# Loop head of TensorE on slot 0, a new order table, and the bf16 parts of q and k written once and loaded with repeated sources

**Profile.** The page is one execution under the profiler, slowest core; times in us unless marked ns, Lnnn a source line. Parts: engine busy times, 40 slices in busy tenths (PEclk is TensorE's granted clock), DMA queues, the critical chain, the costliest instruction groups (busy, mean ns, idle before and its releaser), DMA issues. The chain is left out here.

```text
span 4133.9 us, 93569 instructions
## 1 busy us (share of the span) xinstructions
PE 3785.2 (92%) x27456; PEld 1433.7 (35%) x27456; DVE 3183.6 (77%) x6141; ACT 2796.2 (68%) x5155; POOL 1036.9 (25%) x1419
## 2 busy tenths in 40 slices
PE   4899999999999999999999999985698998988988
PEld 2233333333333333333333333322233433333333
DVE  5888788787887877878778788872687787777865
ACT  0677777777777777777767777773465765666656
POOL 3212213122131221312213123001333333342330
PEclk7899999999999999999999999997799999999998
DMA  6243333333333334323343234302333323333321
GB/s 183 66 106 81 104 96 99 99 81 110 101 97 90 81 110 110 98 80 81 110 113 96 81 79 117 80 1 71 101 107 106 107 95 108 101 108 105 106 93 50
DMA packets 279037, 393.67 MB, mean 95 GB/s; under 512 B 49794, under 2 KB 200834, under 8 KB 278658
## 3 DMA queue, kind: packets, MB, share of 16 engines
q1 hardware_dynamic: 278658, 388.78, 33.8%
HBM read 217.72 MB, written 170.97 MB: 94 GB/s over the span
## 5 line engine op out<-in xcount | busy, mean ns | idle before, releaser
L894 DVE TENSOR_REDUCE cross_mxp<-cross_bank 128x1 f32<-128x512 f32 (+1 forms) x3328 | 2006.6, 664 | 461.4 <-PE cross_bank L591 449.0
L766 ACT ACTIVATE cross_prob<-cross_bank 128x512 f32<-128x512 f32 (+1 forms) x3328 | 1723.1, 610 | 461.3 <-PE cross_bank L650 450.5
L650 PE MATMUL cross_bank<-cross_qst,cross_kst 64*128 64x512 bf16 (+1 forms) x6656 | 918.4, 379 | 7.8 <-ACT cross_prob L766 3.9
L713 PE MATMUL cross_heads<-cross_prob,cross_vp 128*32 128x512 f32 x6656 | 870.6, 605 | 0.2 <-ACT cross_prob L766 0.2
L894 DVE TENSOR_REDUCE expert_mxp<-expert_bank 128x1 f32<-128x512 f32 x1024 | 639.7, 684 | 189.3 <-PE expert_bank L591 183.2
L766 ACT ACTIVATE expert_prob<-expert_bank 128x512 f32<-128x512 f32 x1024 | 535.5, 604 | 331.8 <-PE expert_bank L650 327.4
L591 PE MATMUL cross_bank<-cross_kst,cross_qst 64*128 64x512 bf16 (+1 forms) x4096 | 598.4, 338 | 44.1 <-DVE cross_mxp L894 16.3
L650 PEld LDWEIGHTS cross_bank<-cross_qst,cross_kst 64*128 64x128 bf16 (+1 forms) x6656 | 288.7, 96 | 517.0 <-DVE cross_mxp L894 170.4
L1064 POOL COPY cross_vp<-cross_vs 128x208 f32<-128x208 f32 x256 | 81.8, 365 | 1364.8 <-DVE cross_vs L912 976.6
L591 PEld LDWEIGHTS cross_bank<-cross_kst,cross_qst 64*128 64x128 bf16 x4096 | 170.7, 94 | 726.6 <-DVE cross_mxp L894 377.5
L591 PE MATMUL expert_bank<-expert_kst,expert_qst 64*128 64x512 bf16 x1024 | 198.5, 404 | 136.9 <-DMA expert_kst<-expert_k 125.4
(11 more groups left out here) (166 smaller groups left out, 3180.5 us busy)
## 6 DMA issues: line engine op xcount, KB each, us to landing
cross_k<-cross_parts SPq DMA_DIRECT2D x288, 256.0 KB
cross_kst<-cross_k SPq DMA_DIRECT2D x128, 400.2 KB, 6.4
cross_cT<-in_ctxT SPq DMA_DIRECT2D x16, 1601.0 KB, 8.9
cross_kst<-cross_k SPq DMA_DIRECT2D x128, 200.1 KB, 6.6
cross_q<-cross_parts SPq DMA_DIRECT2D x96, 256.0 KB
expert_q<-expert_parts SPq DMA_DIRECT2D x96, 256.0 KB
expert_k<-expert_parts SPq DMA_DIRECT2D x96, 256.0 KB
cross_qst<-cross_q SPq DMA_DIRECT2D x128, 128.0 KB, 3.1
```

The lines of the kernel that those rows point to most:

```text
L650: mm = pe.matmul(psum[banks[e]][0:KR[kt], :], kst[r, g, hp, half, 128 * kt:128 * kt + KR[kt]], qst[r, g, hp, half, :], start=(half == 0), ...
L713: mm = pe.matmul(heads[32 * j:32 * j + 32, :], vp[g % 2][0:KR[kt], kt, VW * j:VW * j + 32], prob[s % NPROB][0:KR[kt], hp, e, :], start=(kt ...
L766: act.activation(prob[s % NPROB][0:KR[kt], hp, e, :], psum[banks[e]][0:KR[kt], :], ACT.Exp)\
L894: dve.tensor_reduce(out, seen, AX.X, ALU.max).then_inc(ring_free, 1)
```

**Starting point.**

| what | value |
|---|---|
| median time | 4126.0 us (4125.23 to 4130.8, 3 runs) |
| profiled execution | 4135.64 us, its span 4133.9 us |
| granted TensorE clock, mean | 0.952 |
| TensorE (PE) busy | 3785.2 us, 92% |
| VectorE (DVE) busy | 3183.6 us, 77% |
| ScalarE (ACT) busy | 2796.2 us, 68% |
| GpSimd (POOL) busy | 1036.9 us, 25% |
| HBM read, written | 217.72 MB, 170.97 MB |

**Task.**

```python
x = x + tanh(g_xattn) * xattn(layernorm(x), ctx, ctx)      # 16 batches, T 512, C 256, 16 heads of 16, 1601 keys
x = x + tanh(g_ffn) * ffn(layernorm(x))

def xattn(query, key, value):
    q, k, v = heads(query @ Wq.T + bq) / 4, heads(key @ Wk.T + bk), heads(value @ Wv.T + bv)
    return merge(softmax(q @ k.T) @ v) @ Wo.T + bo

def ffn(h):                  # self attention; q, k, v, o projections with low-rank experts
    gates, idx = softmax(top2(relu(h.mean(1) @ gw1.T + gb1) @ gw2.T + gb2))
    # W = Wm + sum over the two experts of gate * U diag(S) V
    q, k, v = W_q h, W_k h, W_v h
    return W_o merge(softmax(q @ k.T) @ v) + b
```

**Modification.** TensorE's loops begin on slot 0 of a block of instructions. `ORDER` has new tables for both stages (lengths and operations are the same, places and banks differ). The six terms come in another order. Each of the three parts is written once to DRAM (three writes where there were six), and the stack loads read a part twice where two terms need it: ten loads per group where there were eight. The stacks have the same shape and the same six terms.

```diff
--- before.py
+++ after.py
@@ -49,13 +49,17 @@
 QSCALE = float(D) ** -0.5
 
 
-TERMS = [(0, 0), (0, 1), (1, 0), (1, 1), (0, 2), (2, 0)]
+
+
+TERMS = [(1, 1), (1, 0), (0, 1), (0, 0), (2, 0), (0, 2)]
+KEPT_Q, KEPT_K = [1, 2, 0], [1, 0, 2]
+PARTS = 3
 
 
 
 FIRST = 4
 HALF_ROWS = [64, 35]
-FILL_DMAS = 8
+FILL_DMAS = 10
 NPROB = 4
 
 
@@ -68,23 +72,23 @@
 
 ORDER = {
     True: """
-        q2 x15 s03 x64 p p x63 h x40 s51 o2 q6 x45 s10 s32 s46 x15 p s13 s02 x54 p s31 x05 x64 a2 a3 s01 s25 x36
-        p x03 s21 s46 x50 p x21 s43 x56 k0 x23 s45 s16 x02 p s45 x03 s16 p x52 s34 s01 s56 r x32 p p x31 x40 s52
-        p s63 x15 x42 M0 k6 s31 x25 s04 p x23 s61 x05 k4 x32 x06 s15 k4 x35 x02 s16 p s45 x31 s06 p x32 s40 x15
-        p h s62 s43 s01 x56 p x25 s43 x06 p s41 s25 s03 x64 p x26 s15 s04 x23 p x56 s20 x43 k1 x50 x46 s23 p s51
-        x43 r s20 p x35 x64 s21 k0 x31 s65 x42 p s06 x31 s45 p x32 x01 s64 p s63 x52 s04 p x61 x25 x30 k4 M6 O1
-        o2 x34 s05 s16 p x05 s32 s14 s06 p t p x04 s21 x63 v5 x21 x40 s63 v5 x34 h s21 x60 p p s54 x61 x23 v0 X1
-        X5 x24 s36 x10 p s32 x45 s16 p x20 s13 s54 p x06 s23 s15 s40 p r x12 x36 M5 o4 v1 s32 s06 s54 x13 p s21
-        s60 x35 p x42 s31 x65 p x32 s04 s16 p s04 x15 s32 p x60 s13 x45 v2 x30 x15 s46 p p x23 s04 s15 x26 v3
-        x40 h s21 s56 p x21 s40 x53 p s41 x26 s05 v3 x21 s46 x05 p s24 s36 s10 x52 p s34 s65 x12 O0 x65 s23 x41
-        p s06 s32 x54 p x60 r s35 s14 s26 p s10 s53 x24 p x16 s02 o4 M3 v1 x60 s45 x21 p x36 s04 x52 p p x01 x34
-        s56
+        x62 x51 q3 x20 s54 x61 q3 x20 s54 s16 s23 x50 p p x61 x02 h s34 k5 x14 s06 x32 p s01 s46 x53 p x10 s42
+        x63 p x10 s52 s46 p x53 s12 x04 k6 x03 s12 s45 x60 p r s13 s26 s54 x01 p x02 s36 x15 p x20 s46 s31 p x52
+        s04 x36 p p x15 s23 x40 M6 o1 k2 x40 x53 s61 k2 x45 s06 s13 x24 p x52 s60 s34 s15 x26 p x32 s40 s61 x35
+        p h x43 s20 x65 p x14 s30 x26 p s15 s04 x32 p x63 s51 x04 k2 x30 s45 s16 x23 p x04 s51 r s32 s06 x45 p
+        a1 x23 s40 s65 x21 p s20 x34 x16 M5 k2 a1 s03 s45 x26 p x21 s03 x64 p s15 x23 s60 p x52 x16 s43 k0 o2
+        s45 s31 x06 p x20 s34 t s65 s12 x03 p p s45 x26 s10 p x54 x62 s31 h v0 s31 x52 s64 p s50 x31 x64 p p x32
+        s16 x45 p s01 x63 s42 v5 s43 x10 x26 O5 s10 s24 s36 x15 r p s15 s04 x23 p x25 s16 x30 M4 O2 X0 x53 s61
+        x24 p s06 s15 s23 x40 p p x50 s23 x61 v4 X0 o2 s13 s40 s56 x21 p x23 s40 x15 p x23 s60 s41 p x50 s62 s43
+        x15 p x21 s60 x43 v5 h v2 o3 v4 x25 s60 x13 p x64 s20 s15 p x62 x30 s14 p x15 s62 x34 p s06 s51 x32 p
+        s46 x50 s21 p x46 r s53 s20 s14 x65 p p x02 s36 s15 x40 v3 M6 x24 s51 x30 p p x65 s34 x21 v0 s56 s42 s13
+        x05 p s04
     """,
     False: """
-        x40 p p x53 h s62 s14 o0 w5 x23 s16 w0 s54 x21 s63 a0 q5 t x40 x26 r q1 k3 x40 s61 x25 k3 a0 x61 s42 x53
-        M0 w6 x45 s12 p x60 s34 x15 p x02 r s64 s13 p s60 s14 x35 p x02 x61 h M3 O4 s25 x06 x31 p p x62 s05 x43
-        o1 O6 s20 s43 x51 p p r x31 h s04 x62 v5 x40 s31 M6 o2 v3 s50 x41 X2 X3 x65 s04 x12 w3 H5 s40 s16 l5 p
-        s20 s13 s46 p p s31 x40 s26 p h x13 g2 s54 s06 c s21 r p p x54 s03 o2 M1 x65
+        p p x13 x54 s02 w6 w1 h s20 x35 o4 q6 x23 s50 x41 p x25 s63 s40 q1 r s46 x50 s23 p x45 x12 x60 k3 M5 t
+        k4 x12 s03 p x65 s40 p h x31 s24 s50 x63 w2 s16 r s45 s03 x21 p p s64 x53 x20 a1 a6 o5 s31 x46 M2 x30 p
+        p x65 x14 x32 h O0 O5 r s61 s24 s30 o6 v5 M1 x36 x40 v2 X3 x61 x45 X0 w2 H0 s31 l6 s04 s53 p s02 s45 s31
+        p p x20 x54 s13 p h g2 s61 s30 c s52 x46 p x14 s30 s56 s21 r p x04 x35 o6 M2
     """,
 }
 EARLY = {True: 8, False: 2}
@@ -398,7 +402,8 @@
         def over_batches(engine, body):
 
             body(0)
-            with nc.Fori(1, B - 2, engines=[engine.engine], hint_back_edge=True) as b:
+            head = {engine.engine: 0} if engine is nc.tensor else None
+            with nc.Fori(1, B - 2, engines=[engine.engine], hint_back_edge=True, head_slot=head) as b:
                 body(b)
             body(B - 2)
             body(B - 1)
@@ -413,7 +418,7 @@
             buffer = (c + 1) % 2
             here = len([x for x in range(-1, c + 1) if (x + 1) % 2 == buffer])
             per_batch = len([x for x in range(-1, NC) if (x + 1) % 2 == buffer])
-            return buffer, here * len(TERMS) * 16, per_batch * len(TERMS) * 16
+            return buffer, here * PARTS * 16, per_batch * PARTS * 16
 
         def split_parts(eng, past, b, c, number):
 
@@ -423,7 +428,7 @@
             n = b * st.splits + 4 * (c + 1)
 
             if c >= 1 or not (isinstance(b, int) and b == 0):
-                eng.wait_ge(parts_out[buffer], b * per_batch + here - len(TERMS) * 16)
+                eng.wait_ge(parts_out[buffer], b * per_batch + here - PARTS * 16)
                 eng.sem_inc(past, 1)
 
             eng.wait_ge(tile_done, number(made) + 1)
@@ -469,16 +474,13 @@
                 buffer = (c + 1) % 2
                 width = T if c < 0 else CW[c]
                 cols = slice(0, T) if c < 0 else slice(512 * c, 512 * c + CW[c])
-                which = 0 if c < 0 else 1
-                dst = qd if c < 0 else kd
+                dst, kept = (qd, KEPT_Q) if c < 0 else (kd, KEPT_K)
                 for part, step in ((0, 1), (1, 3), (2, 4)):
 
                     sp.wait_ge(split, b * st.splits + 4 * (c + 1) + step)
                     sp.sem_inc(sp_past, 1)
-                    for s, term in enumerate(TERMS):
-                        if term[which] == part:
-                            sp.dma_start(dst[:, s, :, :, cols], parts[buffer][:, part, :, 0:width])\
-                                .then_inc(parts_out[buffer], 16)
+                    sp.dma_start(dst[:, kept.index(part), :, :, cols], parts[buffer][:, part, :, 0:width])\
+                        .then_inc(parts_out[buffer], 16)
 
             def parts_in_dram(b):
 
@@ -498,14 +500,18 @@
 
                 if not (isinstance(b, int) and b == 0):
                     sp.wait_ge(tile_full, last_score(b, g) + 1)
-                for stack, src in ((qst, qd), (kst, kd)):
-                    for e in range(2):
-                        sp.dma_start(stack[64 * e:64 * e + 64, g, :, 0, :],
-                                     src[2 * g + e, 0:FIRST].rearrange("s d h n -> (s d) h n"))\
+                for e in range(2):
+                    r, q, k = 64 * e, qd[2 * g + e], kd[2 * g + e]
+                    for i, part in ((0, TERMS[0][0]), (32, TERMS[2][0])):
+                        sp.dma_start(qst[r + i:r + i + 32, g, :, 0, :],
+                                     q[KEPT_Q.index(part)].unsqueeze(0).broadcast_to([2, D, 2, T]))\
                             .then_inc(fill_done[g], 16)
-                        sp.dma_start(stack[64 * e:64 * e + 32, g, :, 1, :],
-                                     src[2 * g + e, FIRST:].rearrange("s d h n -> (s d) h n"))\
-                            .then_inc(fill_done[g], 16)
+                    sp.dma_start(qst[r:r + 32, g, :, 1, :], q[1:3].rearrange("s d h n -> (s d) h n"))\
+                        .then_inc(fill_done[g], 16)
+                    sp.dma_start(kst[r:r + 64, g, :, 0, :], k[0:2].unsqueeze(0).broadcast_to([2, 2, D, 2, st.keys]))\
+                        .then_inc(fill_done[g], 16)
+                    sp.dma_start(kst[r:r + 32, g, :, 1, :], k[1:3].rearrange("s d h n -> (s d) h n"))\
+                        .then_inc(fill_done[g], 16)
 
             def last_score(b, g):
 
@@ -1154,7 +1160,7 @@
 def flamingo_layer(nc, x, ctxT, wx, we, y, out):
 
     def parts(name, n):
-        return nc.dram_tensor(name, (2 * G, len(TERMS), D, 2, n), BF16, kind="Internal").ap()
+        return nc.dram_tensor(name, (2 * G, PARTS, D, 2, n), BF16, kind="Internal").ap()
 
     with ExitStack() as sems:
         run_stage(nc, Stage(True), sems, x, y, ctxT, wx, (parts("cross_q", T), parts("cross_k", KEYS)), "cross")
```

**Forecast.** The prediction took TensorE, busy 92% of the span, as the bound: 4126 - 55 - 100 = 3971, a few us less in the two prologues, giving 3968 us, range 3915 to 4045.

**Effect.** The kernel now needs 2.6% more time.

| | median | range | ratio to before, 95% interval |
|---|---|---|---|
| before, same sessions | 4127.38 us | 4125.23 to 4130.8 | |
| changed kernel | 4235.59 us | 4234.17 to 4238.91 | 1.0263 [1.0245, 1.0280] |

The account below looks back on a forecast made before the run.

Parts of the forecast that it names:

- the loop head: Back edge of TensorE's cross loop: a head on slot 0 removes most of 67 us over twelve back edges, counted as -55.
- the expert stage's wait under the new table: Before the expert stage's maxima: about 8.6 us more TensorE work cuts the 8.03 us wait to about 1, counted as -100.
- nothing for the cross stage: Cross stage: halved writes do nothing, since TensorE waits for no load in the steady state.
- the price of the new loads: Expert stage's way over GpSimd and DRAM: ten loads per group instead of eight, 0.6 us an issue, add 1.2 us.
- The rival case of the prediction: Cross stage: TensorE waits 5 us more for VectorE's maxima in 16 batches, head and expert wait unchanged; about 4150 us, slower 0.03.
- Halved writes: One write per part instead of two: an estimated 1 us off the expert stage's way, nothing for the cross stage.

**Why the prediction was wrong.**

The prediction summed three terms: 55 us less for the loop head, 100 us less for the expert stage's wait under the new table, and nothing for the cross stage, where TensorE waited for no stack load in the steady state. It gave 3968 us; the kernel takes 4235.6 us.

**The main cause.** The step that failed is the price of the new loads. The prediction priced them by their number: ten issues of 0.6 us instead of eight, 1.2 us more on the way. But six of the ten have a source whose outermost dimension is the repeat of 2, and such a load goes over few DMA engines. It reports its landing 3 times where a plain load reports 16 times, and in the middle of one of TensorE's waits for the stacks the DMA engines were 13% busy, the work of two of 16, with two packets under way at a time. It lands late, and the loads behind it on the queue are held up: the plain k load issued next took 3.3 us to issue (median) instead of 0.6 us. So the ten loads of the first cross group took 19.4 us to issue in one batch, and TensorE waited 154.4 us for cross stacks over the kernel, where it had waited 10.3 us. With each repeated load made as two plain loads, and everything else of the change kept, the kernel took 3972.6 us and the cross wait was 7.5 us. The new cross table is not the cause: with the new writes and loads on the old tables and the old loop head the kernel took 4404.1 us, and TensorE waited 123.8 us for cross stacks. With an outermost dimension of 2 but no repeated row, put into the kernel that has the loop head, the new tables and the old bytes, the time went from 3952.9 to 4329.1 us. That tells the dimension from the repetition. The Trainium skill states this rule (DMA: Bandwidth & Descriptors, Rules for kernel authors): an outermost dimension of size c below 16, such as a leading zero-stride broadcast, confines the DMA to at most c engines. The trace agrees, with two engines' worth of work for a dimension of 2, and with 3 landing reports instead of 16, which by themselves don't give the number of engines.

**What the loads cost in all.** Loop head and new tables with the old writes and loads take 3952.9 us; with the new writes and loads 4235.6 us, 283 us more. The stack waits account for 154.4 - 10.4 = 144 us in the cross stage and 86.0 - 0.3 = 86 us in the expert stage. Most of the rest goes with the clock. In the profiled executions (spans of 4234.1 and 3947.8 us, 286 us apart) TensorE was idle 219 us more and busy 67.5 us more (3808.9 instead of 3741.4) for the same 27456 multiplications. Each gap leaves it at half clock for some microseconds (the first maximum behind a 9.08 us gap and 3 us of work after it ran at 0.50), and the mean clock is 0.945 instead of 0.976. The idle time grew by 11 us less than the stack waits, as some other waits became shorter (one for VectorE's V values from 13.6 to 1.5 us).

**The loop head: right in kind, and priced too low.** Each back edge of TensorE's cross loop had cost a wait before its first projection. It was priced at 3.99 us of waiting and 1.62 us of half clock for each of twelve back edges, 67 us, and counted as 55. With the head on slot 0 alone the kernel took 4061.2 us, 67.6 us less: the 47.1 us of waiting went, and 26 us of busy time with them. The full price was the right one. The Trainium skill (Runtime: NRT & Kernel Launch, Instruction fetch mechanics) says that a taken branch whose target isn't in the fetched window stalls; the trace agrees only in part. There is a wait for no other engine, twelve times, once per back edge of the cross loop; but with the head moved the branch goes back over the same loop body, and the wait is gone. What decided here is where the head lies in its block of instructions, and why is open.

**The new tables: right in kind, both sizes missed.** The forecast counted 8.6 us more of TensorE work between the sixth PV step and the first maximum, against a wait of 8.03 us, and took 100 us off; the new cross table it counted as nothing. With the old loads and the head moved, the new tables gave 108.3 us, which is close to 100 by luck: the expert stage became 139.6 us shorter, its wait for the stacks going from 123.3 to 0.3 us, and the cross stage became 26.6 us longer, as TensorE now waits 41.3 us for VectorE's maxima instead of 16.3. In the changed kernel the wait was still 86.0 us: there the ten loads of a group took 9.0 us to issue in one batch, not the 6 us of ten plain ones, and landed later. So only part of the gain was left.

**The cross stage: the sentence that misled.** That "TensorE waits for no load in the steady state" was a fact of the old loads, which had some slack, and not of the stage. A load path that becomes slower by more than its slack turns into a wait, and the view of waits says nothing on how much slack there is. The rival case of the prediction (about 4150 us) had the direction. It said that the new cross table would let TensorE wait 5 us more per batch for VectorE's maxima, with the head and the expert wait unchanged and the loads a little later. That wait did grow, but by 25 us in all and not by 80, the head did help, and the loads were still priced by their number.

**Halved writes.** The prediction gave them no effect on the cross stage, and an estimated 1 us less on the way of the expert stage's k to its stack, which no run measures by itself. They saved 77 MB and no time that shows. Three writes with sixteen plain loads took 3972.6 us, and six writes with eight plain loads 3952.9 us (tables and head the same): the saved writes don't pay for the loads that it then takes.

**What to carry to other kernels.**

Read the outermost dimension of a load's source before its bytes: a leading 2, from a broadcast or from a stride that can't be merged, made a load of 400 KB hold up the loads behind it on its queue. Price a new transfer by a row of one that has the same shape; where there is none, that is the largest uncertainty of the sum, whatever the number of issues says. A low DMA busy share beside a long DMA wait (here 13% in the middle of it) points to a transfer over few engines. Split the gain of a new order by stage before calling its price right: here 108 us was 140 us won in one stage and 27 us lost in the other.

**What the runs showed that was not expected.**

- An issue by SyncE is not always 0.6 us: behind loads with the dimension of 2 a plain k load took 3.3 us (median) and a plain q load 10.15 us in the batch shown, and the next batch's context came late, too (63.2 us of waits with the new loads on the old tables).
- Moving the head of one engine's loop, with no other change, took 67.6 us (1.6%) off the kernel.
